# Row maxima of an attention block sent on in two halves, with the loads around them reordered

**Profile.** One profiled execution on the slowest core, in us unless ns is written; L12 is line 12 of the kernel. 1 busy time (PEld: TensorE's weight loads), 2 busy tenths in 40 slices (PEclk: granted clock), 3 DMA queues, 4 the chain that ended last, 5 costly groups with the idle time before them and its releaser, 6 DMA issues.

```text
span 315.2 us, 5032 instructions
## 1 busy us (share of the span) xinstructions
PE 249.7 (79%) x1528; PEld 204.2 (65%) x1528; DVE 203.6 (65%) x454; ACT 152.7 (48%) x215; POOL 130.2 (41%) x136
## 2 busy tenths in 40 slices
PE   6694958796597697787644969999999999999920
PEld 6474857663575475575533757888888888888810
DVE  2786787865167778535768458767777777777300
ACT  6768604352244252546441345475757566666200
POOL 5486120008701221041326254756565747465330
PEclk9998678699597899879655589999999999999995
DMA  6964560278971191189102972253534344444314
GB/s 222 267 176 116 147 177 2 73 266 293 243 178 67 56 250 35 35 230 246 64 2 74 341 255 52 51 94 62 101 55 99 59 96 61 94 66 86 36 19 148
DMA packets 33624, 39.32 MB, mean 125 GB/s; under 512 B 10925, under 2 KB 25725, under 8 KB 33534
## 3 DMA queue, kind: packets, MB, share of 16 engines
q1 hardware_dynamic: 26334, 25.19, 27.9%
q0 software_dynamic: 7200, 13.29, 19.7%
q10 hardware_dynamic: 64, 0.52, 0.4%
HBM read 25.80 MB, written 7.78 MB: 107 GB/s over the span
## 4 chain that ended last, share of the span: by engine, by line
PE 54%; DVE 14%; DMA 13%; issue 6%; SPq 6%; POOL 2%; ACT 2%; POOLq 1%; ACTq 0%; DVEq 0%
PE ps_t L1229 22%; PE ps_s L1521 12%; PE ps_t L1299 5%; PE ps_s L1276 4%; DMA wex<-L_ffn_wo_kernel 3%; DMA qs<-mneg 3%; PE ps_pv L1312 3%; PE ps_pv L1512 3%; DMA w_raw<-L_attn_Wq 2%; DVE mx L908 2%; DMA ks<-qk 2%; PE ps_w L1229 2%; SPq L342 1%; PE ps_s L1484 1%; SPq L407 1%
## 5 line engine op out<-in xcount | busy, mean ns | idle before, releaser
L616 POOL DMA_INDIRECT mixture_sums<-ys,ets x23 | 46.8, 2035 | 46.4 <-DMA mixture_sums<-ys,ets 26.1
L1166 DVE TENSOR_TENSOR elo<-w,ehi 128x1024 fp32r<-128x1024 f32 x46 | 54.4, 1221 | 6.3 <-issue 4.6
L908 DVE TENSOR_REDUCE mx<-ps_s 128x2 f32<-128x512 f32 x64 | 41.3, 684 | 21.5 <-PE ps_s L1276 21.5
L693 ACT ACTIVATE probs<-ps_t 128x1024 f32<-128x1024 f32 x32 | 32.1, 1024 | 39.8 <-PE ps_t L1299 39.8
L789 ACT ACTIVATE ehi<-w 128x1024 fp32r x46 | 46.1, 1053 | 5.1 <-DVE texp_i L1045 4.1
L1521 PE MATMUL ps_s<-wex,iT 128*128 x184 | 43.7, 381 | 3.3 <-DMA wex<-L_ffn_wo_kernel 2.5
L1229 PE MATMUL ps_t<-ehi,xhi 128*128 128x512 f32 x92 | 40.1, 436 | 1.2 <-issue 0.7
L1276 PE MATMUL ps_s<-ks,qs 128*128 128x256 f32 x128 | 28.7, 344 | 13.8 <-DVE mx L908 12.7
L1521 PEld LDWEIGHTS ps_s<-wex,iT 128*128 128x128 f32 x184 | 33.2, 190 | 7.4 <-issue 3.8
L1229 PE MATMUL ps_t<-ehi,xlo 128*128 128x512 f32 x92 | 37.7, 410 | 0.0
L1229 PE MATMUL ps_t<-elo,xhi 128*128 128x512 f32 x92 | 37.4, 406 | 0.0
(11 more groups left out here) (191 smaller groups left out, 438.6 us busy)
## 6 DMA issues: line engine op xcount, KB each, us to landing
w<-L_ffn_w_kernel SPq DMA_DIRECT2D x16, 512.0 KB, 7.1
wex<-L_ffn_wo_kernel SPq DMA_DIRECT2D x8, 512.0 KB, 8.8
gates<-mod_scratch SPq DMA_DIRECT2D x4, 512.0 KB, 5.3
wmod_sb<-L_wmod SPq DMA_DIRECT2D x3, 512.0 KB, 5.3
qs<-qk SPq DMA_DIRECT2D x12, 128.0 KB, 3.2
qs<-qk POOLq DMA_DIRECT2D x12, 128.0 KB, 3.4
ks<-qk POOLq DMA_DIRECT2D x12, 128.0 KB, 4.3
ks<-qk SPq DMA_DIRECT2D x12, 128.0 KB, 4.3
```

The lines of the kernel that those rows point to most:

```text
L616: nc.gpsimd.indirect_dma_start(out=acc_d, out_offset=bass.IndirectOffsetOnAxis(ap=ets[par][:, TOK:TOK + 1], axis=0), in_=ys[par][:], in_of ...
L693: nc.scalar.activation(probs[:, g % 4], ps_t[g % 2][:], ACT.Exp, scale=1.0 / DH).then_inc(exp_ok, 1)
L908: nc.vector.reduce_max(mx[:, b % 2, qt, NG * hp + 2 * gg:NG * hp + 2 * gg + 2], ps_s[hp][:], AX.X).then_inc(mx_ok, 1)
L1166: nc.vector.tensor_tensor(elo[par][:, k, :], w01[:, bass.ds(e, 1), k, :].rearrange("p e f -> p (e f)"), ehi[par][:, k, :].bitcast(F32), AL ...
```

**Timings so far.**

- median of 3 runs: 315.69 us (315.2 to 320.29)
- the profiled execution: 317.0 us, span 315.2 us
- TensorE busy: 249.7 us (79%)
- VectorE busy: 203.6 us (65%)
- ScalarE busy: 152.7 us (48%)
- GpSimd busy: 130.2 us (41%)
- mean granted TensorE clock: 0.867
- first `score_T` of images 0, 1, 2, 3: at 57.97, 82.54, 110.78, 136.27 us

**Task.**

```python
def reference(x, Wq, bq, ..., gate_kernel, w0_kernel, w1_kernel, wo_kernel, c, wmod):
    # x (4, 256, 256): 4 images of 256 tokens, 16 heads of 16
    mod = (_silu(c) @ wmod).reshape(4, 6, 1, -1)
    sa, ca, ga, sb, cb, gb = (mod[:, i] for i in range(6))
    ga = (2 * (ga >= 0) - 1) * jnp.maximum(jnp.abs(ga), 0.25)      # gb alike
    h = _layernorm(x) * (1 + ca) + sa
    # attention
    q, k, v = ((h @ W + b).reshape(b, l, HEADS, DHEAD) for each of q, k, v)
    a = jnp.einsum('blhd,bLhd->bhlL', q, k) * (1.0 / DHEAD)
    a = jax.nn.softmax(a, axis=-1)
    out = jnp.einsum('bhlL,bLhd->blhd', a, v).reshape(b, l, 256) @ Wo + bo
    x = x + ga * out
    h = _layernorm(x) * (1 + cb) + sb
    # mixture of 8 experts, 2 for each token
    w, i = lax.top_k(h @ gate_kernel, 2)
    combine = einsum('bsk,bske->bse', softmax(w), one_hot(i, 8))
    inter = silu(einsum('bsd,edm->bsem', h, w0)) * einsum('bsd,edm->bsem', h, w1)   # m = 512
    return x + gb * einsum('bse,bsem,emd->bsd', combine, inter, wo)
```

**Modification.** The 16 score units of an image are ordered so that units 0 to 7 cover head groups 0 to 3 of both query tiles, and units 8 to 15 groups 4 to 7. The maxima of an image then come in two halves of eight heads: each half is transposed, split and copied by itself (8 DMAs of half the bytes for an image in place of 4). The first half of image b + 1 goes through at group 4 of loop b, the second after the loop. `score_T` waits for the first half at group 0 and for the second at group 4. SyncE's order is new: experts 0 and 1 are issued after the second stack; the gates stand between the two halves of image 1, expert 2 between those of image 2, and expert 4 between those of image 3. The first `score_T` of a loop stands ahead of the last `weighted` of the loop before, `ranks` and `place` of image b move from the end of loop b + 1 to the start of loop b + 2, and the exponential of the routing weights moves behind the second half.

```diff
--- before.py
+++ after.py
@@ -109,7 +109,7 @@
         rstd = sb("rstd", [P, 2, T], F32)
         mhalf = sb("mhalf", [P, QT], F32)
         euler = sb("euler", [P, QT], F32)
-        mx = sb("mx", [P, 2, QT, HEADS], F32)
+        mx = sb("mx", [P, 2, 2, QT, NG], F32)
         attn_at = top[0]
         whi = sb("whi", [P, 4, KC, D], F32R)
         wlo = sb("wlo", [P, 4, KC, D], F32R)
@@ -123,7 +123,7 @@
         olo = at("olo", [P, KC, L], F32R, top[0])
         hlo = sb("hlo", [P, KC, L], F32R)
         qk = sb("qk", [P, 4, KC, L], F32R)
-        mneg = sb("mneg", [HEADS, 2, L], F32R)
+        mneg = sb("mneg", [NG, 2, L], F32R)
         stack_end = top[0]
         oT = at("oT", [P, HEADS // 4, L], F32, late + 16384)
         on = at("on", [P, QT, D], F32, late + 20480)
@@ -264,7 +264,7 @@
         mT_ps = sem("mT_ps")
         mhi_ok = sem("mhi_ok")
         mlo_ok = sem("mlo_ok")
-        m_in = [sem(f"m_in{p}") for p in range(2)]
+        m_in = sem("m_in")
         t_ps = sem("t_ps")
         exp_ok = sem("exp_ok")
         pv_ps = sem("pv_ps")
@@ -320,9 +320,9 @@
         x2_out = sem("x2_out")
         out_done = sem("out_done")
 
-        def landed(b):
-
-            return 64 * (b // 2 + 1)
+        def landed(b, half):
+
+            return 64 * (2 * b + half + 1)
 
         def stack_rows(engine, b, hp):
 
@@ -397,15 +397,15 @@
             def stack(b):
                 stack_rows(sp, b, 0)
 
-            def maxima(b):
-
-                p = b % 2
+            def maxima(b, half):
+
+                n = NG // 2
                 for i, ready in enumerate((mhi_ok, mlo_ok)):
-                    sp.wait_ge(ready, b + 1)
+                    sp.wait_ge(ready, 2 * b + half + 1)
                     for hp in range(2):
                         r = HR * hp + RS - 1 + RS * i
-                        sp.dma_start(qs[hp][b % 3][r:r + 1, :, :].bitcast(F32),
-                                     mneg[NG * hp:NG * hp + NG, i, :].bitcast(F32)).then_inc(m_in[p], 16)
+                        sp.dma_start(qs[hp][b % 3][r:r + 1, n * half:n * half + n, :].bitcast(F32),
+                                     mneg[n * hp:n * hp + n, i, :].bitcast(F32)).then_inc(m_in, 16)
 
             def keep_x2(b):
 
@@ -424,37 +424,42 @@
 
             stack(0)
             stack(1)
-            stack(2)
-            maxima(0)
+            experts(0, 2)
 
             sp.wait_ge(pad_ok, 2)
             sp.dma_start(acc_d[B * L:B * L + P], h2T[:, 0, :]).then_inc(pad_out, 16)
             sp.dma_start(h2_d[B * L:B * L + P], h2T[:].rearrange("p k t -> p (k t)")).then_inc(pad_out, 16)
             sp.dma_start(info_d.rearrange("(r p) c -> r p c", p=P), pad_info[:]).then_inc(pad_out, 16)
+            stack(2)
+            maxima(0, 0)
+            maxima(0, 1)
 
 
             sp.wait_ge(gate_rows, 2)
             for i, (r, c) in ((GA, (32, 0)), (SBI, (32, D)), (CB1, (64, 0)), (GB, (64, D))):
                 sp.dma_start(mod_d[i], mrow[r:r + B, c:c + D]).then_inc(mod_out, 16)
-            sp.wait_ge(mod_out, 64)
-            sp.wait_ge(wsplit_ok, 4)
-            for i in range(4):
-                sp.dma_start(gates[:, i], mod_d[i].partition_broadcast(P)).then_inc(gates_in, 16)
-            sp.wait_ge(gates_in, 64)
             for b in range(B):
                 if b == 1:
                     stack(3)
-                if b >= 2:
-                    sp.wait_ge(t_ps, NG * b)
-                experts(*((0, 2), (2, 1), (3, 2), (5, 3))[b])
-                if b == 1:
                     sp.wait_ge(hT_ps, B)
                     sp.wait_ge(h_ok, B)
                     load_wex(NE - 1, 1)
-                if b and b + 1 < B:
-                    keep_x2(b - 1)
+                elif b:
+                    sp.wait_ge(t_ps, NG * b)
+                    experts(*((3, 1), (5, 3))[b - 2])
                 if b + 1 < B:
-                    maxima(b + 1)
+                    maxima(b + 1, 0)
+                    if b:
+                        keep_x2(b - 1)
+                        experts(2 * b, 1)
+                    else:
+                        sp.wait_ge(mod_out, 64)
+                        sp.wait_ge(wsplit_ok, 4)
+                        for i in range(4):
+                            sp.dma_start(gates[:, i], mod_d[i].partition_broadcast(P)).then_inc(gates_in, 16)
+                    maxima(b + 1, 1)
+                if b == 0:
+                    sp.wait_ge(gates_in, 64)
                 sp.dma_start(h2_d[L * b:L * b + L, D:2 * D].rearrange("(t p) d -> p t d", p=P),
                              gates[:, GB, b, :].unsqueeze(1).broadcast_to([P, QT, D])).then_inc(gb_out, 16)
 
@@ -679,11 +684,11 @@
                                                     bias=bqk[:, i, m:m + 1])
                     last.then_inc(ready, 1)
 
-            def maxima(b):
-                act.wait_ge(mT_ps, b + 1)
-                if b:
-                    act.wait_ge(m_in[(b - 1) % 2], landed(b - 1))
-                nc.scalar.activation(mneg[:, 0, :], ps_w[0:HEADS, 0:L], ACT.Copy, scale=-1.0).then_inc(mhi_ok, 1)
+            def maxima(b, half):
+                act.wait_ge(mT_ps, 2 * b + half + 1)
+                if b or half:
+                    act.wait_ge(m_in, landed(b, half) - 64)
+                nc.scalar.activation(mneg[:, 0, :], ps_w[0:NG, 0:L], ACT.Copy, scale=-1.0).then_inc(mhi_ok, 1)
 
             def exponentials(b, g):
                 u = NG * b + g
@@ -751,25 +756,28 @@
             zero_qs(2, 1)
             keep_qk(2)
             modulate(3)
+            maxima(0, 0)
             keep_qk(3)
-            maxima(0)
+            maxima(0, 1)
             for b in range(B):
                 for g in range(NG):
                     exponentials(b, g)
+                    if b and g == 0:
+                        keep_o(b - 1, 1)
+                    if g == 4 and b + 1 < B:
+                        maxima(b + 1, 0)
                     if b:
                         if g == 2 - (b == B - 1):
                             split_o(b - 1)
                         elif g == 5 + (b == B - 1):
                             keep_h2T(b - 1)
-                        elif g == 7:
-                            if b + 1 < B:
-                                maxima(b + 1)
-                            exp_gap(b - 1)
                     if g == 5:
                         keep_o(b, 0)
-                if b == 0:
-                    maxima(1)
-                keep_o(b, 1)
+                if b + 1 < B:
+                    maxima(b + 1, 1)
+                if b:
+                    exp_gap(b - 1)
+            keep_o(B - 1, 1)
 
 
             def keep_x(j):
@@ -903,14 +911,14 @@
 
             def row_max(b, u):
 
-                hp, qt, gg = u % 2, u // 8, u // 2 % 4
+                hp, half, qt, gg = u % 2, u // 8, u // 4 % 2, u // 2 % 2
                 dve.wait_ge(s_ps, 16 * b + u + 1)
-                nc.vector.reduce_max(mx[:, b % 2, qt, NG * hp + 2 * gg:NG * hp + 2 * gg + 2], ps_s[hp][:],
+                nc.vector.reduce_max(mx[:, b % 2, half, qt, 4 * hp + 2 * gg:4 * hp + 2 * gg + 2], ps_s[hp][:],
                                      AX.X).then_inc(mx_ok, 1)
 
-            def maxima(b):
-                dve.wait_ge(mhi_ok, b + 1)
-                nc.vector.scalar_tensor_tensor(out=mneg[:, 1, :], in0=ps_w[0:HEADS, 0:L], scalar=-1.0,
+            def maxima(b, half):
+                dve.wait_ge(mhi_ok, 2 * b + half + 1)
+                nc.vector.scalar_tensor_tensor(out=mneg[:, 1, :], in0=ps_w[0:NG, 0:L], scalar=-1.0,
                                                in1=mneg[:, 0, :].bitcast(F32), op0=ALU.mult,
                                                op1=ALU.subtract).then_inc(mlo_ok, 1)
 
@@ -1104,10 +1112,12 @@
                     if u == 8:
                         keep_v(2)
                         split_h(3)
+                elif u == 10:
+                    maxima(0, 0)
                 elif u in (13, 15):
                     keep_lo(3, u // 15)
-            maxima(0)
             keep_v(3)
+            maxima(0, 1)
             for b in range(B):
                 for u in range(16):
                     if b + 1 < B:
@@ -1116,8 +1126,9 @@
                         if u == 3:
                             guard(32, 0)
                             guard(64, D)
-                        elif u == 15:
-                            maxima(1)
+                    elif u == 1:
+                        if b >= 2:
+                            place(b - 2)
                     elif u in (3, 5):
                         divide(b - 1, u // 4)
                     elif u == 7:
@@ -1126,14 +1137,18 @@
                         residual(b - 1)
                         dve.wait_ge(x2_ok, b)
                         variance(1, b - 1)
-                    elif u == 11:
+                    elif u == 12:
                         normalise2(b - 1)
+                    if u == 11 and b + 1 < B:
+                        maxima(b + 1, 0)
```

(44 more changed lines are left out.)

**After the run.** Run time went up by 2.3%.

The kernel after the change takes 323.79 us in the median (321.01 to 324.66); the kernel before took 317.32 us beside it. The ratio is 1.0227, 95% interval 1.0121 to 1.0332: the change made the kernel slower, and the interval leaves open whether by more or less than 2%.

A forecast was written before the change was run, and what follows sets the result against it. TensorE was taken to be held between image loops by the row maxima's chain, all on the path. Gaps of 3, 6.8, 2.4 and 2.5 sum to 14.7 us; less 1 and 1 to 2, net about 11.5: 304 us, 298 to 311.

The forecast's parts named there:

- 14.7 us of closed gaps: TensorE's gaps at loop boundaries: about 3 us at the start, 6.8 between loops 0 and 1, 2.4 and 2.5 later.
- about 3 us given back: In the loops: 1 us for later ps_w, extra transposes and copies; 1 to 2 us of stall from later gates.
- The gap at the start closes, 3 us: Before loop 0: split begins at 53.31, first score_T at 57.97; about 3 us won, last keys and values still to split.
- The gap between loops 0 and 1 closes, 6.8 us: TensorE busy 1.76 of 8.60 us there, copies queued behind gate and expert loads; sending half the maxima ahead wins 6.8.
- The gates land 2 us later, and GpSimd's slack of 10.54 us is used up with 1 to 2 us of stall: Loop 1: gates land perhaps 2 us later, loop runs 12 us earlier; GpSimd's idle before rstd goes, 1 to 2 us return.
- The prediction's own sentence on the other side: Loop 1: GpSimd's chain and residual hold VectorE, early expert loads delay third stack; time near 317 us; within 2% given 0.17.
- 2.4 and 2.5 us at the two later boundaries: Later loop boundaries: TensorE busy 3.11 of 5.50 and 3.32 of 5.80 us; the idle rest counted as 2.4 and 2.5.
- What is gained in attention reaches the end, since the expert stage begins when the last image is routed: From loops to expert stage: all the closed gaps lie on the path, so their sum of 14.7 us counts.

**Why the prediction was wrong.**

The prediction was 304 us, by a sum of 14.7 us of closed gaps less about 3 us given back. Measured were 323.79 us, slower and not faster.

**The main cause.** The gate loads were put behind the first half of the next image's row maxima in SyncE's queue. They went out at 72.36 us in place of 62.60 us and had landed when GpSimd began with them at 80.64 us in place of 70.47 us. From there GpSimd has 15.1 us of fixed work (gates times bias, residual sums of four images, a stack of DMAs to issue) before it can compute the `rstd` of image 0's second layer norm. So this `rstd` started at 95.78 us, as late as before (95.73 us), though its input had been ready at 88.57 us, and VectorE stood idle for 5.92 us, TensorE behind it for 8.1 us. In further traces of the same stretch it started at 96.58 and 95.90 us in the changed kernel and at 93.61 us in the kernel before, so it came as late as before or up to 3 us later. With the gate loads alone put back to their old place, the `rstd` came at 89.38 us and the kernel took 317.25 us, 0.9969 (0.9922 to 1.0016) of the kernel before, where the whole change stood at 1.0227 and 1.0189 in two comparisons. With the late gates put into the kernel before (which also brings two expert loads ahead of the copies of the maxima and sends the fourth stack out behind them), `rstd` came at 96.93 us and the kernel took 1.0123 (1.0000 to 1.0245) of its time. So the place of the gates is worth 2.2 to 2.6% in the changed kernel. Why nothing is won even with the gates in their old place, the other steps below tell.

**Step by step.**

- *The gap at the start closes, 3 us.* The gap closed, the time was not won. The first `score_T` of image 0 moved from 57.97 to 53.96 us, but TensorE then stood 2.81 us for VectorE's reductions, which came behind the gates' arithmetic on VectorE (57.55 to 60.6 us), and the last transposes of the maxima of image 1 began at 73.40 us, against 72.20 us before:

```profile
61.36 1.39 PE L1291 MATMUL ps_s<-ks,qs 128*128 128x256 f32 x4 [2.81 <-DVE mx L916]
...
73.40 0.38 PE L1299 MATMUL ps_w<-ident,mx 128*8 128x128 f32 x2
```

- *The gap between loops 0 and 1 closes, 6.8 us.* About right. The first `score_T` of image 1 moved from 82.54 to 73.54 us. Of these 9.0 us, 7.1 us were left at the input of the `rstd` (95.66 to 88.57 us), because part of loop 1's work had been done in the old gap. That the copies had queued behind other loads holds as well: with the gate loads behind the copies and the expert loads well ahead of them, the kernel before waited 0.70 us for the copies in place of 6.19 us.
- *The gates land 2 us later, and GpSimd's slack of 10.54 us is used up with 1 to 2 us of stall.* This is the step that failed. The chain was named, its slack read rightly, and the landing set by a guess. It was 10.2 us later. To be only 2 us late the gates would have had to go out near 64.6 us; the first half of the maxima, ahead of them in SyncE's order, was ready at 69.8 us, since the scores ahead of it wait for VectorE's reductions. The stall did not follow from the prediction's own figures either: a loop 12 us earlier and a landing 2 us later take 14 us from a slack of 10.54 us, a stall of 3.5 us and not 1 to 2. The arithmetic that should have been done: the slack of 10.5 us must pay for the loop running 7.1 us earlier and for the gates coming 10.2 us later. It falls short by 6.8 us, near the whole lead. The prediction's own sentence on the other side (GpSimd's chain holds VectorE in loop 1, 317 us) was the right mechanism; it did not have the longer wait of the last step below, and its other half, a third stack delayed by early expert loads, did not come (issued at 35.93 us, before at 37.24 us).
- *2.4 and 2.5 us at the two later boundaries.* Nothing came of this. From the `rstd` of image 0 to that of image 2 it was 49.44 us before, 48.62 us after, and 50.81 us in the run with the gates put back. TensorE's idle time at these boundaries (5.50 less 3.11 us) was counted as gain, but by the traces TensorE does not set the pace there; no run shortened what does. It is the chain of image b - 1: residual, variance, `rstd`, normalise, transposes, logits, choice, one after the other, with VectorE in most links. In the chain of waits after the change it runs through the boundary without a gap:

```profile
102.88 1.00 PE ps_w L1382 x8
103.90 0.19 DVE lg L970
...
105.76 0.18 DVE picked L982
105.94 0.34 DVE mneg L921
106.27 0.14 issue
106.41 0.22 PE ps_w L1411 x3
106.62 0.40 PE ps_s L1291 x2
```

  Before the change the same links stood at 102.91, 103.94, 105.80 and 105.97 us. TensorE's busy time in the 5.50 us rose from 3.11 to 4.19 us, and the loop did not get shorter.
- *What is gained in attention reaches the end, since the expert stage begins when the last image is routed.* This holds in part only. The tiles also need down matrices, which the prediction did not count. Their seven late loads stand in SyncE's order behind the copies for four gathers. They went out at 171.80 us before and 170.89 us after, right behind those copies, though attention, the one thing they wait for by themselves, had been over since about 151 us. No run moved them ahead. TensorE waited for the last of them 2.54 us before, 8.88 and 9.76 us in two traces after, 7.04 us with the gates put back, 2.72 us in the kernel before with late gates. With these loads left out (every tile using one matrix that was there), the kernel before took 0.9819, the changed one 0.9887 and the one with the gates put back 0.9712 of the time of the kernel before. So the loads are worth 1.8% before, 3.0 to 3.4% after the change, and 2.6% with the gates put back, the wait and their traffic beside the gathers together; each figure is good to about 1%, so their order is argued with the traces and not shown by the times. A second toll is in it: the granted clock of TensorE in the changed kernel was 1.00 from 179 to 183 us, where it did its last work ahead of the wait, and 0.50 from 187 to 191 us, the 1.2 GHz level, so that the first down projection took 3.77 us in place of 1.99 us:

```profile
179.00:183.00 4.00, 1.82 (x19) 1.37 (x17) 3.59 (x7) 2.86 (x5) 3.37 (x2) 1.00 1.08 377
183.00:187.00 4.00, 0.00 (x0) 0.00 (x0) 0.42 (x2) 0.51 (x1) 2.22 (x3) 0.55 0.80 265
187.00:191.00 4.00, 1.30 (x3) 1.12 (x4) 0.00 (x0) 0.00 (x0) 0.00 (x0) 0.50 0.00 1
```

  These are stretches of the changed kernel, the first number behind the length being TensorE's busy time and the last three the granted clock, the DMA share and GB/s. The Trainium skill says on its page "TensorE: Matmul & The Clock Gate", in the part on the HAM clock gate, that the throttled state is the default and activity releases it. For the fall the trace agrees, with 0.00 us of matmul from 183 to 187 us ahead of the half clock. For the rise it is less simple: in the kernel before TensorE was busy for all of the 8 us from 171 to 179 us and the clock stayed at 0.50 until 183 us:

```profile
171.00:175.00 4.00, 4.00 (x15) 3.43 (x14) 1.99 (x2) 0.60 (x1) 2.17 (x2) 0.50 0.50 151
175.00:179.00 4.00, 4.00 (x24) 3.25 (x25) 1.77 (x12) 0.57 (x2) 1.73 (x2) 0.50 0.94 321
179.00:183.00 4.00, 3.34 (x16) 2.61 (x13) 3.43 (x12) 2.30 (x4) 0.82 (x2) 0.50 1.10 375
```

  Nor does the length of the wait alone decide the toll: in the kernel before with late gates the clock was back at 1.00 from 183 us too, TensorE waited only 2.72 us, and the first down projection took 3.58 us.

**Where the two profiled executions part.** At the input to the tiles the changed kernel was slightly ahead: its first late down matrix was issued at 170.89 us against 171.80 us. The last one was waited for until 189.57 us against 187.72 us, 1.85 us later; the first down projection took 1.78 us more; the second began at 197.05 us against 193.35 us, 3.70 us later; and the spans are 319.3 and 315.2 us. So in these two the late gates took the gain, and the loss came at the down matrices. The changed kernel's execution is the fastest of its runs; in the second trace of it the first down projection began at 192.80 us and the span was 323.9 us.

**What stays open.** Why the late loads land later in the new order. From the issue of the first to the end of TensorE's wait it was 15.9 us in the kernel before and 15.8 us in the kernel before with late gates, but 18.7 and 18.6 us in two traces of the changed kernel and 17.9 us with the gates put back. In these traces the scatter of the last image's routing entries by GpSimd began 10.4 and 11.7 us behind the first of these loads where they took less than 16 us, and 8.4, 7.4 and 9.4 us behind it where they took more. Scatter and loads may delay each other. That is an argument from five traces, and no run took the scatter away. On the page "DMA: Bandwidth & Descriptors", in the section on queues, rings and completion order, the Trainium skill states that a semaphore increment lands only after every earlier write of the same DMA engine, across its queues. No run here shows whether that made the difference.

**What to carry to other kernels.**

A queue that issues DMAs in program order turns each wait on computed data into a wait of all that stands behind it: before a load is moved behind such a wait, take the time at which that wait ended in the trace, and follow the load's consumer to the engine that needs its result. Slack is eaten from both ends, by a landing that comes later and by the need for it that comes earlier, and both have to be subtracted. Idle time of an engine at a boundary is a gain only if that engine, and not a serial chain through another one, sets the length of the loop.

**What the runs showed of the hardware.**

- The seven late loads, 3.5 MB, needed 15.8 to 18.7 us from the first issue to the last landing, though issued in the same order; the spread of 2.9 us is larger than the gain of 2.4 us that was hoped for at a boundary.
- TensorE at full clock can end up later. In the changed kernel its clock was granted in full from 175 to 183 us, so that it was ready for the down matrices 4.5 us earlier than before; in the kernel before it was at 0.50 until 183 us. The lead bought only a longer wait, in which the clock fell, and the first down projection took 1.78 us more. A long wait is not needed for that: after a wait of 2.72 us in the kernel before with late gates it took 3.58 us, after one of 2.54 us in the kernel before 1.99 us.
- Where VectorE waited for GpSimd's `rstd`, the profile named no releaser ("issue", 5.92 and 9.31 us). Only the timeline of the other engine showed for what it waited.
